# The low-rank products of a batched adapter kernel one tile later, and its last batch finished on the chip

**Trace summary.** One profiled execution on the slowest core, in us unless ns is written; L12 is line 12 of the kernel. 1 busy time (PEld: TensorE's weight loads), 2 busy tenths in 40 slices (PEclk: granted clock), 3 DMA queues, 4 the chain that ended last, 5 costly groups with the idle time before them and its releaser, 6 DMA issues.

```text
span 1459.8 us, 28907 instructions
## 1 busy us (share of the span) xinstructions
PE 1398.7 (96%) x11136; PEld 1371.1 (94%) x11136; DVE 1345.4 (92%) x1746; ACT 767.0 (53%) x883; POOL 56.4 (4%) x70
## 2 busy tenths in 40 slices
PE   4999999999999999999999999999999999999992
PEld 4999999999999999999999999999999999999991
DVE  7899999999999999999999999999999989999872
ACT  4445555555455555555545654555555555555541
POOL 0000000000000000000000000000000000000001
PEclk8999999999999999999999999999999999999996
DMA  6777869988799886998779987899879987798836
GB/s 239 253 230 239 276 232 285 269 286 274 216 302 269 270 272 210 291 272 280 251 235 288 276 261 237 263 284 273 273 234 282 272 275 261 225 297 239 249 125 130
DMA packets 109480, 372.04 MB, mean 255 GB/s; under 512 B 12064, under 2 KB 21280, under 8 KB 109344
## 3 DMA queue, kind: packets, MB, share of 16 engines
q1 hardware_dynamic: 100128, 336.64, 68.1%
q0 software_dynamic: 9216, 33.56, 13.4%
HBM read 303.04 MB, written 67.11 MB: 254 GB/s over the span
## 4 chain that ended last, share of the span: by engine, by line
PE 67%; DVE 16%; issue 8%; DMA 4%; ACT 1%; SPq 0%; POOL 0%; POOLq 0%; DVEq 0%; ACTq 0%
PE tb L765 41%; PE tb L771 21%; DMA outT<-y 4%; DVE w_raw L486 3%; DVE w_lo L489 3%; DVE form_lo L489 2%; PE bx L718 2%; DVE y_lo L489 2%; PE ta L731 2%; DVE y L489 2%; DVE t_parts L489 1%; DVE b_parts L489 1%; ACT w_hi L303 0%; ACT form_hi L303 0%; DVE y L486 0%
## 5 line engine op out<-in xcount | busy, mean ns | idle before, releaser
L765 PE MATMUL tb<-form_hi,w_hi 128*128 128x256 f32 x3584 | 881.2, 283 | 16.4 <-ACT w_hi L303 12.0
L765 PE MATMUL tb<-form_lo,w_hi 128*128 128x256 f32 x3584 | 881.0, 283 | 0.0
L303 ACT ACTIVATE w_hi<-w_raw 128x1024 fp32r<-128x1024 f32 x448 | 474.9, 1060 | 532.5 <-PE tb L765 447.3
L765 PEld LDWEIGHTS tb<-form_hi,w_hi 128*128 128x128 f32 x3584 | 688.2, 192 | 22.0 <-ACT w_hi L303 10.4
L765 PEld LDWEIGHTS tb<-form_lo,w_hi 128*128 128x128 f32 x3584 | 688.6, 192 | 5.3
L489 DVE TENSOR_TENSOR w_lo<-w_raw,w_hi 128x1024 fp32r<-128x1024 f32 x448 | 548.0, 1223 | 14.7 <-ACT w_hi L303 14.5
L771 PE MATMUL tb<-form_hi,w_lo 128*128 128x256 f32 x3584 | 505.2, 284 | 5.7 <-DVE w_lo L489 5.5
L771 PEld LDWEIGHTS tb<-form_hi,w_lo 128*128 128x128 f32 x3584 | 463.2, 192 | 7.6 <-DVE w_lo L489 7.4
L486 DVE TENSOR_TENSOR w_raw<-w_raw 128x1024 f32<-128x1024 f32 x256 | 313.1, 1223 | 0.0
L489 DVE TENSOR_TENSOR form_lo<-x_raw,form_hi 128x1024 fp32r<-128x1024 f32 x110 | 133.2, 1224 | 5.6 <-ACT form_hi L303 5.6
L303 ACT ACTIVATE form_hi<-x_raw 128x1024 fp32r<-128x1024 f32 x112 | 116.9, 1045 | 15.9 <-DMA x_raw<-xT 7.5
(11 more groups left out here) (40 smaller groups left out, 389.0 us busy)
## 6 DMA issues: line engine op xcount, KB each, us to landing
w_raw<-wT SPq DMA_DIRECT2D x448, 512.0 KB, 5.1
x_raw<-xT SPq DMA_DIRECT2D x110, 512.0 KB, 6.4
outT<-y SPq DMA_DIRECT2D x64, 512.0 KB, 6.7
outT<-y POOLq DMA_DIRECT2D x56, 512.0 KB, 8.2
a_raw<-aT SPq DMA_DIRECT2D x56, 128.0 KB, 4.5
outT<-q POOLq DMA_DIRECT2D x6, 512.0 KB, 10.4
y<-xT SPq DMA_DIRECT2D x2, 512.0 KB, 8.1
b_raw<-bT SPq DMA_DIRECT2D x8, 128.0 KB, 7.1
```

What stands on the lines that cost most here:

```text
L303: return nc.scalar.activation(out, in_, COPY)
L765: last = nc.tensor.matmul(out, w_hi[u % 2][:, k * P:(k + 1) * P], x[:, k * HALF_TOK:(k + 1) * HALF_TOK], start=k == 0 and n == 0, stop=False)
```

**Starting point.**

| from the profile before | value |
|---|---|
| TensorE busy | 1398.7 us (96%) |
| VectorE busy | 1345.4 us (92%) |
| ScalarE busy | 767.0 us (53%) |
| GpSimd busy | 56.4 us (4%) |
| mean granted clock of TensorE | 0.986 of full |
| moved by DMA | 372.04 MB, mean 255 GB/s |
| one unit of 24 matmuls, from its start to the next one's | 2.88 us |
| ScalarE copy y<-ta, 128x1024, x56 | 1.02 us each |
| last unit ends (chain of work) | 1423.7 us |
| DMA, the last two of 40 slices of the span | 125 and 130 GB/s |

**Task.**

```python
# x (8, 512, 2048) float32; ids (8,) choose one of 8 adapters for each batch
# weight (8, 2048, 2048), A (8, 2048, 16), B (8, 16, 2048), all float32
x = x + einsum('bsi,boi->bso', x, weight[ids])     # x is now y
t = einsum('bni,bri->bnr', x, B[ids])
x = x + einsum('bnr,bor->bno', t, A[ids]) * 1.0
```

**Patch.**

`times_b` of tile j comes one unit later, after unit 38 + 3j instead of 37 + 3j; tile 6 then comes after the next batch's first unit and tile 7 after its fourth. The split of y by ScalarE comes one turn later, and VectorE's split of b moves into the turn of its split of y. `times_a` of tiles 0 to 6 comes one unit later, with its copy; a's raw piece has two buffers and is loaded three turns ahead of its split.

The q buffers, and two of the x buffers as a fourth part, become one tile `kept`. In the last batch y is written there in place of its operands and isn't stored tile by tile. In the tail VectorE adds 11 of the 16 low-rank tiles from PSUM to y on chip; ScalarE copies the other 5 (every third) to on-chip memory, where GpSimd adds them. SyncE then stores each finished tile j with a plain DMA, whose pieces in on-chip memory are 256 elements long. The eight adding DMAs of the last batch are gone.

```diff
+LAST = BATCH - 1
+TAIL_TURN, TAIL_BANKS = 3, 6
+
+TA_AFTER = {6: 0, 10: 1, 14: 2, 18: 3, 22: 4, 26: 5, 29: 6, 32: 7}
 TA_COPY = {u + 1: j for u, j in TA_AFTER.items()}
-A_HI = {4 * j + 2: j for j in range(OT)}
-A_LO = {4 * j + 3: j for j in range(OT)}
-BX_AFTER = {37 + 3 * j: j for j in range(OT)}
-Y_HI = {35 + 3 * j: j for j in range(OT)}
-B_LO = {36 + 3 * j: j for j in range(OT)}
+A_HI = {2: 0, 7: 1, 11: 2, 15: 3, 19: 4, 23: 5, 27: 6, 30: 7}
+A_LO = {u + 1: j for u, j in A_HI.items()}
+A_LOAD = {u - 3: j for u, j in A_HI.items() if j > 0}
+Y_STORE = {36 + 3 * j: j for j in range(OT)}
+Y_HI = {36 + 3 * j: j for j in range(OT)}
 Y_LO = {37 + 3 * j: j for j in range(OT)}
-Y_STORE = {36 + 3 * j: j for j in range(OT)}
+BX_AFTER = {38 + 3 * j: j for j in range(OT)}
...
-        x_raw = [sb(f"x_raw{i}", PIECE, f32) for i in range(4)]
+        x_first = [sb(f"x_first{i}", PIECE, f32) for i in range(2)]
...
-        q11, q12, q21 = (sb(n, OT * HALF_TOK, f32) for n in ("q11", "q12", "q21"))
+        kept = sb("kept", 4 * OT * HALF_TOK, f32)
+        q11, q21, q12, spare = (kept[:, n * OT * HALF_TOK:(n + 1) * OT * HALF_TOK] for n in range(4))
+        x_raw = [x_first[0][:, :], x_first[1][:, :], spare[:, 0:PIECE], spare[:, PIECE:2 * PIECE]]
...
-        a_raw = sb("a_raw", 2 * P, f32)
+        a_raw = [sb(f"a_raw{i}", 2 * P, f32) for i in range(2)]
...
+        def kept_y(j, first=0, count=4):
+
+            return kept[:, :].rearrange("p (n j t) -> p n j t", n=4, j=OT)[:, first:first + count, j, :]
+
+        def in_four(flat):
+            return flat[:, :].rearrange("p (n t) -> p n t", t=HALF_TOK)
+
+        def y_of(b, j):
+            return kept_y(j) if isinstance(b, int) and b == LAST else in_four(y[j % 2])
...
+            return bank[tile % TAIL_BANKS]
+
+        def tail_sb(n):
+            return (y[0], y[0], y[1], y[1], x_first[0])[n][:, n % 2 * TOKENS:(n % 2 + 1) * TOKENS]
+
+        def tail_y(tile):
+            return kept_y(tile // 2, tile % 2 * 2, 2)
+
+        def scalar_turns(tile):
+
+            return tile // TAIL_TURN
...
-                    if prev and u % 4 == 0 and 4 <= u <= 28:
-                        sp.wait_ge(a_ready, b * OT - OT + u // 4)
-                        load_a(before, u // 4)
+                    if prev and u in A_LOAD:
+                        j = A_LOAD[u]
+                        if b * OT - OT + j >= 2:
+                            sp.wait_ge(a_ready, b * OT - OT + j - 1)
+                        load_a(before, j)
...
-                    if u in Y_STORE:
+                    if more and u in Y_STORE:
                         store(b, Y_STORE[u])
...
-            store(BATCH - 1, OT - 1)
+            for j in range(OT):
+                by_scalar = scalar_turns(2 * j + 2)
+                sp.wait_ge(tail_vector, 2 * j + 2 - by_scalar)
+                if by_scalar:
+                    sp.wait_ge(tail_pool, by_scalar)
+                sp.dma_start(in_four(out_pair(LAST, j)), kept_y(j)).then_inc(tail_stored, 16)
             for i in range(2):
-                sp.wait_ge(stored[i], 16 * BATCH * OT // 2)
-                sp.wait_ge(added[i], 16 * (BATCH - 1) * OT // 2)
-            sp.wait_ge(tail_added, 16 * OT)
+                sp.wait_ge(stored[i], 16 * LAST * OT // 2)
+                sp.wait_ge(added[i], 16 * LAST * OT // 2)
+            sp.wait_ge(tail_stored, 16 * OT)
...
-                copy(y_hi[:, :], y[j % 2][:, :]).then_inc(y_hi_ready, 1)
+                copy(in_four(y_hi), y_of(b, j)).then_inc(y_hi_ready, 1)
...
-                    if prev and u == 0:
+                    if prev and u == 1:
                         split_y(b - 1, OT - 1)
                         split_b(b - 1, OT - 1)
...
-                    if prev and u == 3:
+                    if prev and u == 4:
...
+                act.wait_ge(added[i], 16 * LAST * OT // 2)
+            for n, tile in enumerate(range(TAIL_TURN - 1, 2 * OT, TAIL_TURN)):
+                act.wait_ge(tail_ta_done, tile + 1)
+                copy(tail_sb(n), tail_bank(tile)).then_inc(tail_scalar, 1)
...
-                nc.gpsimd.dma_start(out_pair(last, j), tail_pair(j),
-                                    accum_op=ADD).then_inc(tail_added, 16)
+            for n, tile in enumerate(range(TAIL_TURN - 1, 2 * OT, TAIL_TURN)):
+                pool.wait_ge(tail_scalar, n + 1)
+                nc.gpsimd.tensor_tensor(tail_y(tile), in_four(tail_sb(n)), tail_y(tile), ADD).then_inc(tail_pool, 1)
...
+                if isinstance(b, int) and b == LAST:
+                    return
...
-            def c_tile(j, n):
-                return y[j % 2][:, n * HALF_TOK:(n + 1) * HALF_TOK]
+            def c_tile(b, j, n):
+                return y_of(b, j)[:, n, :]
...
-                sub(y_lo[:, :], y[j % 2][:, :], y_hi[:, :]).then_inc(y_lo_ready, 1)
+                sub(in_four(y_lo), y_of(b, j), in_four(y_hi)).then_inc(y_lo_ready, 1)
...
+                        split_b(b - 1, OT - 1)
                         split_y(b - 1, OT - 1)
                     if u in Y_LO:
+                        split_b(b, Y_LO[u])
                         split_y(b, Y_LO[u])
...
-                    if prev and u == 1:
-                        split_b(b - 1, OT - 1)
-                    if u in B_LO:
-                        split_b(b, B_LO[u])
-                    if prev and u == 4:
+                    if prev and u == 5:
                         split_t(b - 1)
...
+            for tile in range(2 * OT):
+                if tile % TAIL_TURN != TAIL_TURN - 1:
+                    dve.wait_ge(tail_ta_done, tile + 1)
+                    add(tail_y(tile), in_four(tail_bank(tile)), tail_y(tile)).then_inc(tail_vector, 1)
...
-                    if prev and u == 2:
+                    if prev and u == 0:
+                        times_b(b - 1, OT - 2, True)
+                    if prev and u == 3:
                         times_b(b - 1, OT - 1, True)
...
+            times_b(LAST, OT - 2, True)
+            times_b(LAST, OT - 1, True)
...
+                freed = tile - TAIL_BANKS
+                if freed >= 0 and freed % TAIL_TURN == TAIL_TURN - 1:
+                    pe.wait_ge(tail_scalar, scalar_turns(freed) + 1)
+                elif freed >= 0:
+                    pe.wait_ge(tail_vector, freed + 1 - scalar_turns(freed))
+                nc.tensor.matmul(tail_bank(tile), form_hi[0][:, tile * P:(tile + 1) * P], t_parts[:, :],
+                                 start=True, stop=True).then_inc(tail_ta_done, 1)
```

More of the change, by code:

```diff
@@ L30 @@
 A11, A12, A21, A22 = 0, 1, 2, 3
-TA_AFTER = {5: 0, 9: 1, 13: 2, 17: 3, 21: 4, 25: 5, 28: 6, 32: 7}
+LAST = BATCH - 1
+TAIL_TURN, TAIL_BANKS = 3, 6
+TA_AFTER = {6: 0, 10: 1, 14: 2, 18: 3, 22: 4, 26: 5, 29: 6, 32: 7}
 TA_COPY = {u + 1: j for u, j in TA_AFTER.items()}
-A_HI = {4 * j + 2: j for j in range(OT)}
-A_LO = {4 * j + 3: j for j in range(OT)}
-BX_AFTER = {37 + 3 * j: j for j in range(OT)}
-Y_HI = {35 + 3 * j: j for j in range(OT)}
-B_LO = {36 + 3 * j: j for j in range(OT)}
+A_HI = {2: 0, 7: 1, 11: 2, 15: 3, 19: 4, 23: 5, 27: 6, 30: 7}
[3 more added lines that the diff above has]
+Y_HI = {36 + 3 * j: j for j in range(OT)}
 Y_LO = {37 + 3 * j: j for j in range(OT)}
-Y_STORE = {36 + 3 * j: j for j in range(OT)}
+BX_AFTER = {38 + 3 * j: j for j in range(OT)}
 def unit(u):
@@ L123, in low_rank_chain @@
         w_loaded = [sem(f"w_loaded{i}") for i in range(WSLOTS)]
-        b_loaded, a_loaded = sem("b_loaded"), sem("a_loaded")
+        b_loaded, a_loaded = sem("b_loaded"), [sem(f"a_loaded{i}") for i in range(2)]
         tail_a_loaded = [sem(f"tail_a_loaded{i}") for i in range(2)]
@@ L127, in low_rank_chain @@
         added = [sem(f"added{i}") for i in range(2)]
-        tail_added = sem("tail_added")
+        tail_stored = sem("tail_stored")
         ones_ready, eye_ready = sem("ones_ready"), sem("eye_ready")
@@ L139, in low_rank_chain @@
         tail_a_hi, tail_a_ready = sem("tail_a_hi"), sem("tail_a_ready")
-        tail_ta_done, tail_scalar, tail_vector = sem("tail_ta_done"), sem("tail_scalar"), sem("tail_vector")
+        tail_ta_done, tail_scalar = sem("tail_ta_done"), sem("tail_scalar")
+        tail_vector, tail_pool = sem("tail_vector"), sem("tail_pool")
         block = ctx.enter_context(nc.Block())
@@ L157, in w_landed, with tail_bank @@
             return 16 * (8 * b + u // WSLOTS + 1)
-        def tail_bank(j, h):
-            bank = (ta[:, 0:TOKENS], ta[:, TOKENS:2 * TOKENS], tb[0][:, :], tb[1][:, :], tb[2][:, :], tb[3][:, :])
[L161 to L171, removed]
+        def kept_y(j, first=0, count=4):
[4 more added lines that the diff above has]
+            return kept_y(j) if isinstance(b, int) and b == LAST else in_four(y[j % 2])
+        def tail_bank(tile):
+            bank = (ta[:, 0:TOKENS], ta[:, TOKENS:2 * TOKENS], tb[0][:, :], tb[1][:, :], tb[2][:, :], tb[3][:, :])
+            return bank[tile % TAIL_BANKS]
[5 more added lines that the diff above has]
+            return tile // TAIL_TURN
```

(42 more changed lines are left out.)

**Effect.** Run time went down by 1.6%.

The changed kernel took 1440.51 us (median of 4, 1437.38 to 1443.03) against 1465.32 us (median of 4 runs of the kernel before, 1461.32 to 1467.64): 24.8 us less, a ratio of 0.9835 with a 95% interval of 0.9807 to 0.9862. The forecast was 1450 us, 1443 to 1457. The two profiled executions lie closer together than the medians, 1443.03 us after and 1461.47 us before: the one after is the longest of its four, the one before is 3.9 us under this median of its kernel and 3.5 us under the one of the 13 runs beside the experiments. The traces therefore have 18.5 us of difference in span to explain, not 24.8.

The account below looks back on a forecast made before the run. The prediction took the tensor engine to bound the body, at 96% of the span, with the vector engine at 92%. It summed 5 us from the body and 11 us from the end: 1465.96 - 16 = 1450 us, range 1443 to 1457.

Parts of the forecast that it names:

- 5 us from the body: Body, 40 to 1420 us: nearly all 8.2 us of TensorE's y_lo waits go, part returns as w_lo waits; 5 us gained.
- 11 us from the tail: End of kernel: plain stores replace eight adding DMAs, so the last byte lands near 1448.5 instead of 1459.8 us.
- allowance of up to 2 us for 1 KB pieces of on-chip rows: Tail: up to 2 us lost because the last batch's plain stores read 1 KB pieces of on-chip rows.
- 12.4 us: Tail: the last batch's 4.19 MB, 24 us with adding DMAs, would take 12.4 us as plain stores.
- 8.2 us of waits for y_lo: Body: TensorE stands 8.2 us in 19 waits ahead of the products with b; nearly all should go.
- 2.3 us for t_parts: Body, 40 to 1420 us: TensorE stands still 2.3 us for t_parts.
- VectorE gives part of it back: Body: VectorE's work stays the same with less slack, so part of the 8.2 us may return as w_lo waits.
- The feared other side: Tail gains nothing from 1 KB stores; in the body ScalarE delays w_hi and w_lo, 6 us more: 1472 us; slower 0.03.

**Why the prediction missed its size.**

The forecast took 5 us from the body, by a whole unit of matmuls between the split of y and the product with b that reads it, and 11 us from the tail, by plain stores in place of adding DMAs: 16 us less, 1450 us, 1443 to 1457. The direction and both places of the gain were right, and both terms too small; the time came out at 1440.51 us, 9.5 us under the forecast and 2.5 us under its range.

- **The main cause: two gains that add up.** With the new tail alone the kernel took 1449.86 us, 15.1 us less than before; with the later schedule alone 1453.5 us, 11.4 us less; with both 1440.51 us, 24.8 us less.
- **The tail, forecast 11 us, was 13.2 us in the traces** (22.8 us from the last split of y to the end, against 36.0; with the new tail alone 23.7). The step was right in kind. With the DMA engines full the adding DMAs moved 206 GB/s and the plain stores 341, and before the last adding DMA the engines ran dry, as it was issued only after a pause of GpSimd of 15.29 us. With the old tail's DMAs issued by GpSimd as plain stores, in a kernel that leaves out the addition, the pause was gone and 22.2 us were left, so it is the addition inside the transfer that cost, not that GpSimd issues it. Mis-sized was the allowance of up to 2 us for 1 KB pieces of on-chip rows, on top of 12.4 us that were worked out from the plain queue's mean of 339 GB/s: the pieces went at 341, no slower than that mean. From the first store's issue to the end it was 14.5 us (the first bytes moved 1.3 us after the issue), where the forecast had 16.
- **The body, forecast 5 us, gave 7 to 8 us in the traces and 11.4 us in the medians.** The seven batches behind the first took 1226.2 us before, 1218.3 in the changed kernel and 1219.3 with the later schedule alone. The step that failed is the size of this term: it took 8.2 us of waits for y_lo from the matmuls' rows as the whole loss, left the 2.3 us for t_parts out of the sum, and let 5 us be the gain. A wait also holds the weight load behind it: in a turn taken apart in the trace TensorE lost 0.97 us where the matmul's row said 0.73. On the weight loads' rows of those seven batches the waits fell from 16.3 to 9.6 us, and to 10.1 with the later schedule alone.
- **That VectorE gives part of it back was right.** Waits for w_lo on the weight loads rose from 1.6 to 9.9 us. That VectorE, 93% busy, no longer gets the pauses of TensorE would explain it, but isn't shown; its new order of work alone doesn't, as they were 1.6 us with the splits late and the products with b in their new places.
- **That it is the unit between split and product that gains was tested.** With the splits one unit later as well, the weight loads' waits were back at 19.5 us, the seven batches took 1225.2 us, and the kernel took 1449.54 us. With only the products with a later it took 1462.41 us, 2.5 us less than before, so most of the body's gain is in front of the products with b.
- **The feared other side didn't come.** That was plain stores no faster than adding ones, and ScalarE, with more in one turn, holding up the weights' high parts, w_hi. The stores were faster, and VectorE's waits for w_hi in the body were 6.1 us after and 13.3 before.
- **What stays open.** The batches' 7.9 us and the tail's 13.2 make 21.1 of the 24.8 us. The traces' spans differ by 18.5 us alone, since the first batch ended 2.6 us later in the trace after; one visible piece of that is a stop for a piece of x near 47 us, which took 3.3 us there, 1.6 before and 0.4 with the later schedule alone. The profiled execution before took 1461.47 us, 3.5 us under the median of its kernel (1464.94 us over 13 runs), the one after 1443.03 us, 2.5 us over its own: this makes up the step from 18.4 to 24.4 us. What makes executions of one kernel differ by some 6 us isn't shown by these runs, so the part of the 11.4 us that no trace shows stays without a cause.

**What to carry to other kernels.**

Where a result is complete but for a small term, and the operands' buffers are free, add the term on chip and store once: with the DMA engines full the adding DMAs at the end moved 206 GB/s, and plain stores 341 and 391. In an in-order schedule near saturation, leave a whole unit of work between a split and the matmul that reads it, and count waits of TensorE by its weight loads' rows rather than the matmuls': they came nearer to the time gained here (6.7 and 5.4 us less, for 7.9 us), though still under it. Compare a profiled execution's own time with the median before a difference of two traces is taken for the difference of two kernels.

**What was not expected of the hardware.**

DMAs that add moved 206 GB/s with the DMA engines full, against 341 GB/s for plain stores in 1 KB pieces and 391 for plain stores in 4 KB pieces issued by GpSimd. Plain stores issued by GpSimd needed no pause; adding ones left it standing 15.29 us ahead of the eighth, and 14.5 and 14.7 us in two other kernels with the old tail. GpSimd's add of 128x512 in on-chip memory took 1.28 us, VectorE's, reading PSUM, 0.68 us, with both running at once. In the turn taken apart above, TensorE's first weight load after a wait started only when the wait ended (557.00 us, the split having started at 555.66 us and taken 1.22 us).
